# Two tiles in one loop body, the norms' shift and the mask bias on ACT, and pair 1's scores ahead of the output product

### What is the reference?

```python
# layer 0: attention
xn = layer_norm(x, norm_w, norm_b)
att = einsum('bnhl,bmhl->bnmh', q, k) + (1.0 - mask) * -1000000.0
y = einsum('bnmh,bmhl->bnhl', softmax(att, axis=2), v)
h = layer_norm(y, sb_norm_w, sb_norm_b) * (1.0 + scale) + shift
x = x + silu(h) @ out_w + out_b
# layer 1: state space
xn = _layernorm(x, ln_g, ln_b) * (1.0 + scale) + shift
x_in, z = split(xn @ in_proj_w.T)
u = silu(causal_conv(x_in, conv_w) + conv_b)
dt_r, B, C = split(u @ x_proj_w.T);  dt = softplus(dt_r @ dt_proj_w.T + dt_proj_b)
for each t:
    h = h * exp(dt_t * A) + (dt_t * u_t) * B_t
    y_t = sum_n(h * C_t)
y = (y + u * D_param) * silu(z)
return x + gate * (y @ out_proj_w.T)
```

### What was edited?

- The loop body holds two tiles (`BODIES = 2`), and the loop makes half as many turns.
- For each norm ACT turns the sign of the mean and multiplies it by `rstd` in four 128x1 operations; DVE's `norm_shift` is gone.
- ACT makes the mask bias, as 1e6 * mask - 1e6; DVE's operation is gone.
- On PE, pair 1's scores `S1` come ahead of the output product `OUT`. On DVE the shift of these scores moves from k = 14 to 13 and the first part of the output from 13 to 14.
- A few pieces move by a unit or two (`V_AT`, `MIX_AT`, `XZ_AT`).

```diff
+BODIES = 2
+
...
 FINISH_AT, STAGED_AT = 2, 3
-OUT_AT = (13, 16)
-SHIFT_AT = (1, 14, 17, 20, 34, 36, 44, 46)
+OUT_AT = (14, 16)
+SHIFT_AT = (1, 13, 17, 20, 34, 36, 44, 46)
 Y_AT = (30, 31, 58, 59)
-YS_AT, YM_AT, HS_AT = 0, 1, (9, 11)
-X1_AT, X1S_AT, X1M_AT = 16, 16, 17
-X_AT, XM_AT, MASK_AT = 23, 29, 51
-V_AT = (18, 21)
+YS_AT, HS_AT = 0, (9, 11)
+X1_AT, X1S_AT = 16, 16
+X_AT, MASK_AT = 23, 51
+V_AT = (18, 20)
 CONV_AT, SILU_AT = (27, 28, 31, 32), (29, 30, 33, 34)
...
 X1R_AT, X1Z_AT = 17, (18, 18, 19, 19)
-MIX_AT = (22, 22, 23, 23)
-XR_AT, XZ_AT, AFFINE_AT = 24, (31, 32, 33, 36), (55, 56)
+MIX_AT = (22, 23, 23, 24)
+XR_AT, XZ_AT, AFFINE_AT = 24, (29, 31, 33, 36), (55, 56)
 Q_AT, K_AT, C_AT = (58, 59), (61, 61), (1, 1, 3, 11)
...
 BEHIND = {
-    -1: ("S0", "B2", "C2", "B3", "YN"), 0: ("T0", "C3", "Z2", "Z3"), 1: ("OUT", "S1"), 2: ("O", "S2", "V0"), 3: ("S3", "V1", "T1", "X"),
+    -1: ("S0", "B2", "C2", "B3", "YN"), 0: ("T0", "C3", "Z2", "Z3"), 1: ("S1", "OUT"), 2: ("O", "S2", "V0"), 3: ("S3", "V1", "T1", "X"),
     4: ("PV0", "T2", "U0", "U1"), 5: ("PV1", "T3", "PV2", "U2"), 6: ("PV3", "U3", "S4"), 7: ("XD", "S5", "T4"),
...
         wait_slot = sb("wait_slot", P, 1)
-        eps_col = sb("eps_col", P, 1)
+        eps_col, mask_off = sb("eps_col", P, 1), sb("mask_off", 2, 1)
...
-        stats, mv, lnv, rstd, shift = (sb(n, P, 2, SUB, w) for n, w in (("stats", 6), ("mv", 2), ("lnv", 1), ("rstd", 1), ("shift", 1)))
+        stats, mv, lnv, rstd, shift, mean_off = (sb(n, P, 2, SUB, w) for n, w in (("stats", 6), ("mv", 2), ("lnv", 1), ("rstd", 1), ("shift", 1), ("mean_off", 1)))
         xn, xm, qh = sb("xn", P, DC, TOK), sb("xm", P, DC, TOK), sb("qh", P, DC, TOK)
...
         aggr, logged, rstd_ready, shift_ready, z_ready = ([sem(f"{n}{k}") for k in range(2)] for n in ("aggr", "logged", "rstd_ready", "shift_ready", "z_ready"))
+        mean_turned = [sem("mean_turned0"), sem("mean_turned1")]
         cond_kept, cond_loaded = sem("cond_kept"), sem("cond_loaded")
...
             front_per = len(work.front.at) // len(front)
-            with loop(1, TILES - 3) as i:
-                last = Work(work.kinds, True, None, False, i * front_per + (work.front.before - front_per))
-                body(i, Work(work.kinds, True, last))
+            with loop(0, (TILES - 4) // BODIES) as turn:
+                i = turn * BODIES + 1
+                last = Work(work.kinds, True, None, False, turn * (BODIES * front_per) + work.front.before)
+                for n in range(BODIES):
+                    last = Work(work.kinds, True, last)
+                    body(i + n, last)
             n = TILES - 4
...
                 nc.scalar.activation(lnv[:, which], mv[:, which, :, 1:2], ACT.Ln, bias=eps_col[:, 0:1]).then_inc(logged[which], 1)
+                nc.scalar.activation(mean_off[:, which], mv[:, which, :, 0:1], ACT.Copy, scale=-1.0).then_inc(mean_turned[which], 1)
                 act.wait_ge(logged[which], count + 1)
                 nc.scalar.activation(rstd[:, which], lnv[:, which], ACT.Exp, scale=-0.5).then_inc(rstd_ready[which], 1)
+                act.wait_ge(mean_turned[which], count + 1)
+                act.wait_ge(rstd_ready[which], count + 1)
+                for s in range(SUB):
+                    ins = nc.scalar.activation(shift[:, which, s], mean_off[:, which, s], ACT.Identity, scale=rstd[:, which, s])
+                ins.then_inc(shift_ready[which], 1)
...
+            def take_mask(tile):
+
+                act.wait_ge(x_loaded, tile * 32 + 32)
+                nc.scalar.activation(mask_bias[0:2], s_mask[:], ACT.Identity, scale=1e6, bias=mask_off[:, 0:1]).then_inc(mask_ready, 1)
+
...
                         normalise(0, tile, s, xz, xz)
+                if k == MASK_AT:
+                    take_mask(tile)
                 if k in AFFINE_AT:
...
             step(v.memset(eps_col[:], EPS))
+            step(v.memset(mask_off[:], -1e6))
             for bnk, free in ((front[0], emptied[0]), (front[1], emptied[1]), (front[2], emptied[2]), (yb[0], y_emptied[0]), (yb[1], y_emptied[1])):
...
-            def norm_shift(which, count):
-
-                vec.wait_ge(rstd_ready[which], count + 1)
-                v.scalar_tensor_tensor(out=shift[:, which], in0=mv[:, which, :, 0:1], scalar=-1.0, in1=rstd[:, which], op0=ALU.mult, op1=ALU.mult).then_inc(shift_ready[which], 1)
-
-            def take_mask(tile):
-
-                v.tensor_scalar(mask_bias[0:2], s_mask[:], 1.0, 1e6, ALU.subtract, ALU.mult).then_inc(mask_ready, 1)
...
                     statistics(0, xz)
-                if k == XM_AT:
-                    norm_shift(0, tile)
-                if k == MASK_AT:
-                    take_mask(tile)
             def attention_step(a, products, k):
...
                     statistics(1, z)
-                if k == YM_AT:
-                    norm_shift(1, j * 2)
                 for c in range(DC):
...
                     statistics(1, xt)
-                if k == X1M_AT:
-                    norm_shift(1, j * 2 + 1)
                 if k in CONV_AT:
...
-VEC_FIRST = 6
+VEC_FIRST = 7
 VEC_SILU, VEC_GATE = VEC_FIRST + 2, VEC_FIRST + 3
```

### What does the profiler show before the change?

The page is one execution under the profiler, slowest core; times in us unless marked ns, Lnnn a source line. Parts: engine busy times, 40 slices in busy tenths (PEclk is TensorE's granted clock), DMA queues, the critical chain, the costliest instruction groups (busy, mean ns, idle before and its releaser), DMA issues.

```text
span 2651.0 us, 38438 instructions
## 1 busy us (share of the span) xinstructions
PE 1981.9 (75%) x10696; PEld 918.3 (35%) x10696; DVE 2385.8 (90%) x3213; ACT 1620.8 (61%) x2901; POOL 2272.7 (86%) x1620
## 2 busy tenths in 40 slices
PE   5788787787878778787877778787778878765543
PEld 3544243243424334343433434233343424322111
DVE  2449999999999999999999998999999999999987
ACT  2467666756756675666667566666756666665532
POOL 0018999989899899989989998998999899999997
PEclk9798798888878888887878988887897888877655
DMA  4033324343432443333244333334433332434330
GB/s 129 29 101 75 72 64 110 99 95 81 99 74 66 104 104 91 84 91 78 71 104 104 91 85 91 75 74 104 104 85 90 88 75 69 108 92 95 95 87 8
DMA packets 166905, 227.86 MB, mean 86 GB/s; under 512 B 31089, under 2 KB 83217, under 8 KB 166738
## 3 DMA queue, kind: packets, MB, share of 16 engines
q1 hardware_dynamic: 163186, 222.43, 35.2%
q10 hardware_dynamic: 3552, 3.84, 0.4%
HBM read 175.24 MB, written 50.99 MB: 85 GB/s over the span
## 4 chain that ended last, share of the span: by engine, by line
POOL 35%; DVE 21%; issue 18%; PE 17%; ACT 8%; DVEq 1%; DMA 0%; POOLq 0%; SPq 0%; ACTq 0%
POOL bu L446 23%; POOL hp L454 10%; DVE hp L895 10%; DVE hp L904 6%; PE front L1029 4%; PE yb L1149 3%; PE acc L1138 2%; ACT stage L529 2%; ACT da L628 2%; PE front L1057 2%; PE front L1061 1%; POOL xt L435 1%; DVE smax L832 1%; ACT z L517 1%; PE front L1123 1%
## 5 line engine op out<-in xcount | busy, mean ns | idle before, releaser
L446 POOL TENSOR_TENSOR bu<-rep,b_rep 128x512 f32<-128x512 f32 x1024 | 1541.8, 1519 | 174.8 <-DVE hp L895 151.5
L895 DVE TENSOR_TENSOR_SCAN hp<-da,bu 128x512 f32<-128x512 f32 x1024 | 1225.8, 1209 | 86.1 <-ACT da L628 53.1
L628 ACT ACTIVATE da<-rep,a_col 128x504 f32<-128x504 f32 x1024 | 701.7, 688 | 426.5 <-DVE hp L895 416.2
L1138 PE MATMUL acc<-hp,sel_red 128*32 128x512 f32 x2048 | 362.0, 787 | 329.4 <-DVE hp L904 283.8
L454 POOL TENSOR_TENSOR hp<-hp,c_rep 128x512 f32<-128x512 f32 x432 | 574.0, 1329 | 10.0 <-DVE hp L895 10.0
L904 DVE TENSOR_TENSOR hp<-hp,c_rep 128x512 f32<-128x512 f32 x592 | 516.8, 875 | 0.0
L1029 PE MATMUL front<-xm,w_in 128*128 128x512 f32 x512 | 301.1, 727 | 70.1 <-DVE pre L868 32.5
L1138 PEld LDWEIGHTS acc<-hp,sel_red 128*32 128x32 f32 x2048 | 45.5, 121 | 533.6 <-issue 372.8
L1029 PEld LDWEIGHTS front<-xm,w_in 128*128 128x128 f32 x512 | 106.0, 225 | 222.7 <-issue 100.1
L435 POOL TENSOR_TENSOR xt<-xt,out_b_all 128x256 f32<-128x256 f32 x64 | 48.8, 766 | 149.5 <-DMA xt<-in_x 115.0
L1057 PE MATMUL front<-mask_bias,sel_b 128*128 128x512 f32 x256 | 161.1, 716 | 2.9 <-DVE da L788 2.0
(11 more groups left out here) (110 smaller groups left out, 2898.6 us busy)
## 6 DMA issues: line engine op xcount, KB each, us to landing
rep<-staged SPq DMA_DIRECT2D x512, 256.0 KB, 6.3
staged<-stage SPq DMA_DIRECT2D x64, 512.0 KB, 4.8
xz<-in_x SPq DMA_DIRECT2D x16, 512.0 KB
xt<-in_x SPq DMA_DIRECT2D x16, 512.0 KB, 8.3
gate<-gate_rows SPq DMA_DIRECT2D x32, 256.0 KB, 3.9
x_rows<-xt SPq DMA_DIRECT2D x16, 512.0 KB, 4.7
x_keep<-x_rows SPq DMA_DIRECT2D x16, 512.0 KB, 4.5
out_x<-gate SPq DMA_DIRECT2D x16, 512.0 KB, 3.2
```

Source lines behind the costliest of these rows:

```text
L446: nc.gpsimd.tensor_tensor(bu[:, k % BU_RING], rep4[:, c % 2, 1, q], b_rep[:, g], ALU.mult).then_inc(bu_ready, 1)
L628: nc.scalar.activation(seqs(da[k % 2][:])[:, :, 1:T], seqs(rep4[:, c % 2, 0, q])[:, :, 1:T], ACT.Exp, scale=a_col[:, u:u + 1]).then_inc(da ...
L895: v.tensor_tensor_scan(hp[:, k % HP_RING], da[k % 2][:], bu[:, k % BU_RING], 0.0, ALU.mult, ALU.add).then_inc(scanned, 1)
L1138: ins = t.matmul(acc[SD * q:SD * q + SD], sel_red[:], hp[:, (n * QD + q) % HP_RING], start=False, stop=(n % NG == NG - 1), tile_position=( ...
```

### How long did it take before?

| | |
|---|---|
| time, median of 3 (lowest to highest) | 2653.8 us (2650.62 to 2654.06) |
| profiled execution: its time, its span | 2652.82 us, 2651.0 us |
| mean granted clock of PE | 0.829 of full speed |
| busy in the span: DVE | 2385.8 us (90%) |
| POOL | 2272.7 us (86%) |
| PE | 1981.9 us (75%) |
| ACT | 1620.8 us (61%) |
| stretch 1265 to 1421 us, one tile in the loop: DVE, POOL busy | 148.40 us, 143.28 us |
| same stretch: PE, ACT busy; granted clock | 121.54 us, 101.43 us; 0.85 |
| ACT's 128x4 exponential for `rstd`, mean of 48 | 206 ns |

### Did it help?

Slower: a run takes 1.3% more time than it did.

| | before | after |
|---|---|---|
| time, median (lowest to highest) | 2653.42 us (2650.62 to 2654.06) | 2687.55 us (2684.92 to 2691.3) |
| ratio, 95% interval | | 1.0129 (1.0108 to 1.0150) |
| span of the profiled execution | 2651.0 us | 2685.2 us |

The change costs 34 us. The page's first part, of the kernel after: busy us, share of the span, instructions.

The account below looks back on a forecast made before the run. DVE, with POOL close behind, was taken to bound the loop. 1.6 + 1.2 - 1.4 = 1.4 us a tile, 22 us in sixteen tiles, plus 9 us of loop ends made 31 us; 29 counted: 2625 us, range 2595 to 2650.

Parts of the forecast that it names:

- Two tiles in a body save six of twelve loop ends, 9 us.: At the loop's ends: one first scan waited 1.54 us for a decay; six such waits saved are 9 us.
- DVE sheds 1.6 us a tile, ACT's new work puts 1.4 us back on the scans: 0.2 us a tile, 3 us.: In DVE's scan chain: mask and shifts leaving save 1.6 us; of ACT's 3.7 us, 1.4 us lands on scans.
- The new order gives 1.2 us a tile net, 19 us.: On PE, pair 1's scores ahead of the output product: 1.5 us a tile back, less 0.3 us for later output.
- DVE sets the loop, POOL keeps a little of a gain.: Steady loop: in a 156 us tile DVE is busy 148.4 us, POOL 143.3 us; of 31 us, 29 us counted.
- The way to slower that was named: In the loop: all 3.7 us of ACT's work lands on scans, later output stops DVE: 2665 us; slower 0.09.

### Why was the prediction wrong?

The main cause of the slowdown: with two tiles, PE's loop body no longer stays with the engine, and each way back to its top makes PE wait for instructions. PE's branch took 6432 ns in place of 208 ns (medians), the DMA packets that carry PE's instructions (queue 8) rose from 27 to 96, and DVE and POOL ran dry behind it: DVE's longest wait for scores grew from 1.9 to 7.0 us. The kernel before with two tiles in PE's body and nothing else changed took 2692.34 us against 2654.53 us, 38 us more. The changed kernel with one tile in the body took 2644.14 us.

The Trainium skill bears on this in "Runtime: NRT & Kernel Launch", section "Instruction fetch mechanics". It gives PE an instruction store of 128 KiB, refilled in blocks of 16 KiB, and says that a taken branch whose target lies outside the current window of two such blocks (pages) stalls until the target has been fetched. The stall agrees with this case: 6432 ns at a way back of the two-tile body. The window of two blocks doesn't fit what PE did here, and the measurement decides. Two tiles of PE's program were 13 packets of queue 8, 0.21 MB, so one tile is some 0.1 MB, more than six such blocks; a body of one tile went back to its top eleven times and fetched nothing in the loop, and a body of two tiles fetched all of it each turn.

Point by point:

- **Two tiles in a body save six of twelve loop ends, 9 us.** This step failed, and its sign was wrong. The forecast took a loop end as a fixed price to be paid half as often, the 1.54 us that one scan waited. PE's way back was almost free (208 ns) and became dear: with nothing changed in the kernel before but PE's body, two tiles in it and five ways back cost 38 us, four tiles and two ways back 18 us. On the other engines the longer body didn't save either: in the changed kernel, with PE kept at one tile, two tiles on ACT, DVE, POOL and SP took 2655.32 us against 2644.14 us with one everywhere. In the changed kernel's tiles that follow no way back, DVE's first scan did come 1.5 us sooner than before (3.39 against 4.87 us behind the last one; a tile is 64 scans, called units 0 to 63), as the forecast had it, but the steps to units 2 and 3 were 1.0 us longer in tiles 4, 8 and 10 (1.5 us with tile 6 counted).
- **DVE sheds 1.6 us a tile, ACT's new work puts 1.4 us back on the scans: 0.2 us a tile, 3 us.** Both terms held, and the net was small by a little. With one tile in the body, the old order, and the norms' shift and the mask bias on ACT, the kernel took 2643.89 us against 2651.04 us, 7 us less; a part of that can be ACT's shorter way back, told below. The unit whose gap held the mask operation became 1.28 us shorter, 1.15 us had been counted. ACT's new work was near its size too, 3.7 us a tile by the forecast: four shifts of 283 ns and a sign change of 213 ns, three times a tile, and the mask's 493 ns are 4.5 us of single durations a tile, which overlap to 2.9 us of busy time (46 us in sixteen tiles). Of that, 1.25 us a tile came back as waits for decays (33.1 to 45.6 us in ten tiles), where 1.4 us had been counted.
- **The new order gives 1.2 us a tile net, 19 us.** The wait went as forecast, the net was mis-sized: it is about nothing. With one tile in the body the offload gave a ratio of 0.9970 to the kernel before, and 0.9964 with the new order and its moved pieces added. DVE waited 14.9 us in ten tiles for scores without the new order, and 0.6 us with it. But the attention's output projection stands behind the state-space output on PE and came later: DVE now waited 1.04 us for it in each of the ten tiles, 10.4 us, a wait that wasn't there before. I had allowed 0.3 us, and only for the output itself.
- **DVE sets the loop, POOL keeps a little of a gain.** DVE held its place in kernels whose PE body was one tile: in one tile of 153 us of the changed kernel with one tile in the body, DVE was busy for 146.0 us and POOL for 141.5 us. In the changed kernel PE held up the top of every second tile. What POOL kept of a gain wasn't isolated.
- **The way to slower that was named** (all of ACT's work on the scans and a late output, 2665 us) wasn't the one. Its sum was off too: 3.7 less 1.6 us a tile over sixteen tiles, less 9 us of loop ends, is 25 us more, or 2679 us. Slower was given a chance of 0.09 with no thought of the size of the loop's body, which the diff doubled in plain sight.

### What carries over to other kernels?

Unrolling a hardware loop isn't free: here a PE loop whose body stayed with the engine went back in 0.2 us, and one whose body didn't lost 7.6 to 9.1 us of the kernel's time for each way back. Before a body is doubled, look at the page's instruction queues. One that is silent during the loop says that the body fits as it is, not that a doubled one will: here some 0.1 MB stayed and 0.21 MB didn't. The number of tiles can differ from engine to engine, so a longer body can be kept off the engine that can't hold it, though the other engines gained nothing by theirs (2655.32 against 2644.14 us). Where the body didn't fit, fewer and longer turns cost less than more and shorter ones: 18 us with four tiles, 38 us with two. And when a product is moved ahead of another on an in-order engine, count what stands behind both.

### What did the runs show that was not expected?

- ACT also paid for its way back, before the change too: its next instruction came 2.4 to 2.7 us behind the branch in each turn of the kernel before but the last. With the offload and one tile in the body it came 0.22 to 0.26 us behind, and queue 14 carried 86 instruction packets in place of 140. What made the difference wasn't isolated, so a part of the 7 us put down to the offload may be this, although it doesn't show at the top of a tile: the steps to units 0 to 3 were together 0.6 us longer than before, not shorter. POOL's way back changed as well: its next instruction came 0.3 us behind the branch in the kernel before, 2.5 to 2.7 us with two tiles in the body of the kernel before on all engines, and 0.4 us in the changed kernel. DVE's next instruction came 0.4 us behind its branch in every kernel.
- PE's clock at the top of a turn was at the lower of its two levels. The windows of the kernel after (start, end and length in us; then busy us and count of PE, PEld, DVE, ACT, POOL; granted clock; DMA share; GB/s):

```profile
978.00:984.00 6.00, 1.93 (x8) 0.20 (x8) 4.23 (x12) 4.83 (x13) 4.33 (x4) 0.50 1.08 219
984.00:987.00 3.00, 0.62 (x1) 0.50 (x2) 0.00 (x0) 1.40 (x2) 1.99 (x2) 0.50 0.99 193
987.00:997.00 10.00, 8.77 (x24) 3.42 (x22) 4.15 (x5) 2.75 (x6) 1.27 (x1) 0.50 0.01 4
```

In the kernel before, the stretch 1132 to 1137 us at the same place had 0.97. The first sixteen score matmuls took 1.97 us in place of 1.09 us, at each of the five stops, which lengthened each stop by about one microsecond more. The clock was already at 0.50 when the stop began, so the runs don't show the stop to be the cause of the fall. In the kernel before it fell at the same place: PE had waited 2.69 us for DVE, and the clock was 0.50 from 1129.0 to 1132.2 us. But it was back at 1.00 from 1132.4 to 1139.0 us, while with a stop it stayed low for much longer, as here at the top of another turn of the kernel after:

```profile
1296.50:1313.50 17.00, 10.16 (x31) 4.12 (x32) 7.46 (x16) 5.52 (x12) 7.73 (x6) 0.50 0.57 116
```
